# Row of maxima at partition 0, high query parts below it, two restack transfers per head, and a revised order of the middle units

### What does this kernel compute?

```python
# B, S, D, H, DH = 2, 1024, 256, 16, 64
q = (xq @ wq).reshape(b, sq, H, DH).transpose(0, 2, 1, 3)
k = (ctx @ wk).reshape(b, sk, H, DH).transpose(0, 2, 1, 3)
v = (ctx @ wv).reshape(b, sk, H, DH).transpose(0, 2, 1, 3)
scores = jnp.einsum('bhqd,bhkd->bhqk', q, k) / math.sqrt(DH)
attn = jax.nn.softmax(scores, axis=-1)
out = jnp.einsum('bhqk,bhkd->bhqd', attn, v)
...
x = mha(h1, h1, attn1_wq, attn1_wk, attn1_wv, attn1_wo, attn1_bo) + x      # self
x = mha(h2, context, attn2_wq, attn2_wk, attn2_wv, attn2_wo, attn2_bo) + x # cross
x = glu_ff(h3, ff_w1, ff_b1, ff_w2, ff_b2) + x
```

### What was edited?

In HB the low parts of the queries stay in the lower half's place and all four parts of ST are now copied as they lie into partitions 64 to 127; partitions 0 to 63 get the high parts of queries and keys, and the row of maxima and the row of ones move from partition 64 to partition 0. The separate copy of the high query parts (QD) goes, with the wait that kept it from being overwritten; the self-attention's restack takes two transfers per head where it took four. The order of SELF_UNIT and SELF_LAGS is new; FIRST_UNIT and LAST_UNIT stay. Cross-attention keeps four transfers.

```diff
-Q_HI, Q_LO, K_HI, K_LO = range(4)
+Q_LO, Q_HI, K_HI, K_LO = range(4)
...
 SELF_UNIT = (
...
-    ("max", 0, 1, 7), ("rest", 5), ("scores", 12), ("values", 3), ("projB", 0), ("rest", 6), ("scores", 13),
-    ("slot", 3), ("slot", 4), ("scores", 14), ("rest", 7), ("row", 0, 1), ("v", 1, 0), ("scores", 15),
-    ("values", 4), ("values", 5), ("scores", 16), ("normT1", 0), ("slot", 5), ("max", 1, 0, 0), ("max", 1, 0, 1),
...
+    ("max", 0, 1, 6), ("max", 0, 1, 7), ("scores", 12), ("projB", 0), ("rest", 6), ("scores", 13), ("slot", 3),
+    ("slot", 4), ("values", 3), ("row", 0, 1), ("rest", 7), ("scores", 14), ("v", 1, 0), ("scores", 15),
+    ("values", 4), ("values", 5), ("normT1", 0), ("slot", 5), ("max", 1, 0, 0), ("max", 1, 0, 1), ("scores", 16),
...
-    ("scores", 28), ("normT", 1), ("rest", 13), ("scores", 29), ("values", 12), ("lo", 1), ("rest", 14),
-    ("slot", 14), ("row", 1, 0), ("rest", 15), ("scores", 30), ("scores", 31), ("max", 1, 1, 0), ("max", 1, 1, 1),
-    ("values", 13), ("slot", 15), ("out", 0, 0), ("scores", 32), ("values", 14), ("max", 1, 1, 2), ("max", 1, 1, 3),
-    ("values", 15), ("scores", 33), ("slot", 16), ("out", 0, 1))
+    ("normT", 1), ("slot", 12), ("rest", 13), ("rest", 14), ("slot", 13), ("scores", 29), ("lo", 1), ("row", 1, 0),
+    ("values", 12), ("slot", 14), ("rest", 15), ("scores", 30), ("scores", 31), ("max", 1, 1, 0), ("max", 1, 1, 1),
+    ("slot", 15), ("out", 0, 0), ("values", 13), ("scores", 32), ("values", 14), ("slot", 16), ("max", 1, 1, 2),
+    ("max", 1, 1, 3), ("values", 15), ("scores", 33), ("out", 0, 1))
...
-SELF_LAGS = {"POOL": {"norm1": 1, "lo": 5, "rest": 1, "norm": 9},
-             "ACT": {"scores": -1, "row": -2, "hi": 5, "q": -1, "out": -1, "norm1": -8},
-             "DVE": {"rest": -4, "v": -1, "k": 2, "values": -2, "q": 1, "normT": -2, "proj": -2, "norm": -3}}
+SELF_LAGS = {"POOL": {"norm1": -1, "lo": 8, "rest": -1, "norm": 12},
+             "ACT": {"scores": -1, "row": 1, "hi": 6, "q": -2, "out": 1, "norm1": -8, "v": -2},
+             "DVE": {"rest": -4, "v": -6, "k": -4, "values": -2, "q": 1, "normT": -2, "proj": 1, "norm": -3}}
...
-        self.restack_dmas = 4
+        self.restack_dmas = 2 if self.kt > 1 else 4
...
-        QD = sb("query_copies", [P, 2, S], F16)
...
-                    moves = [(hb[0:DH, QS:QM + 1, :], queries(a, g, 0)[rows, :].unsqueeze(1).to_broadcast([DH, 2, S]))]
                     if ai == 0:
-                        moves += [(hb[0:DH, KH:KL + 1, :], ST[rows, K_HI:K_LO + 1, :]),
-                                  (hb[DH:P, QS:KH + 1:KH - QS, :], ST[rows, Q_LO:K_HI + 1, :]),
-                                  (QD[DH:P, h, :], ST[rows, Q_HI, :])]
-                        if g:
-                            sp.wait_ge(s.maxed, a.max_items * (2 * g - 1 + h))
+                        moves = [(hb[0:DH, QS:KH + 1:KH - QS, :], ST[rows, Q_HI:K_HI + 1, :]),
+                                 (hb[DH:P, :, :], ST[rows, :, :])]
...
-                        last = mm(m[:, HALF:2 * HALF], QD[DH:P, h, q], hb[DH:P, KH, HALF:2 * HALF], start=True, stop=True)
+                        last = mm(m[:, HALF:2 * HALF], hb[DH:P, QM, q], hb[DH:P, KH, HALF:2 * HALF], start=True, stop=True)
...
-                    act.dma_start(HB[DH:DH + 1, par, what[1], QM, t0 * P:S].rearrange("a (t q) -> a t q", t=TPB - t0),
+                    act.dma_start(HB[0:1, par, what[1], QM, t0 * P:S].rearrange("a (t q) -> a t q", t=TPB - t0),
...
-                        G.memset(HB[DH:P, par, h, part, :].bitcast(F32), 0.0).then_inc(cleared, 1)
+                        G.memset(HB[0:DH, par, h, part, :].bitcast(F32), 0.0).then_inc(cleared, 1)
...
-                        G.memset(HB[DH:DH + 1, par, h, KL, :], 1.0).then_inc(cleared, 1)
+                        G.memset(HB[0:1, par, h, KL, :], 1.0).then_inc(cleared, 1)
```

More of the change, by code:

```diff
@@ L85 @@
-    ("slot", 3), ("slot", 4), ("scores", 14), ("rest", 7), ("row", 0, 1), ("v", 1, 0), ("scores", 15),
-    ("values", 4), ("values", 5), ("scores", 16), ("normT1", 0), ("slot", 5), ("max", 1, 0, 0), ("max", 1, 0, 1),
-    ("scores", 17), ("hi1", 0), ("norm", 0), ("slot", 6), ("values", 6), ("v", 1, 1), ("rest", 8), ("scores", 18),
-    ("scores", 19), ("values", 7), ("max", 1, 0, 2), ("max", 1, 0, 3), ("normT", 0), ("slot", 7), ("slot", 8),
-    ("lo1", 0), ("rest", 9), ("norm1", 1), ("scores", 20), ("scores", 21), ("projA", 0), ("values", 8), ("hi", 0),
@@ L95 @@
-    ("slot", 14), ("row", 1, 0), ("rest", 15), ("scores", 30), ("scores", 31), ("max", 1, 1, 0), ("max", 1, 1, 1),
-    ("values", 13), ("slot", 15), ("out", 0, 0), ("scores", 32), ("values", 14), ("max", 1, 1, 2), ("max", 1, 1, 3),
-    ("values", 15), ("scores", 33), ("slot", 16), ("out", 0, 1))
+    ("rest", 0), ("scores", 2), ("max", 0, 1, 4), ("max", 0, 1, 5), ("scores", 3), ("q", 1, 0), ("slot", 0),
+    ("slot", 1), ("scores", 4), ("values", 0), ("rest", 1), ("scores", 5), ("q", 1, 1), ("slot", 2), ("rest", 2),
@@ new lines @@
+    ("values", 1), ("scores", 6), ("scores", 7), ("k", 1, 0), ("scores", 8), ("rest", 3), ("values", 2),
+    ("rest", 4), ("scores", 9), ("k", 1, 1), ("scores", 10), ("norm1", 0), ("scores", 11), ("rest", 5),
+    ("max", 0, 1, 6), ("max", 0, 1, 7), ("scores", 12), ("projB", 0), ("rest", 6), ("scores", 13), ("slot", 3),
+    ("slot", 4), ("values", 3), ("row", 0, 1), ("rest", 7), ("scores", 14), ("v", 1, 0), ("scores", 15),
+    ("values", 4), ("values", 5), ("normT1", 0), ("slot", 5), ("max", 1, 0, 0), ("max", 1, 0, 1), ("scores", 16),
@@ new lines @@
+    ("slot", 6), ("norm", 0), ("scores", 17), ("values", 6), ("scores", 18), ("rest", 8), ("v", 1, 1), ("hi1", 0),
+    ("scores", 19), ("values", 7), ("max", 1, 0, 2), ("max", 1, 0, 3), ("normT", 0), ("lo1", 0), ("projA", 0),
+    ("slot", 7), ("slot", 8), ("rest", 9), ("scores", 20), ("scores", 21), ("values", 8), ("hi", 0), ("norm1", 1),
+    ("scores", 22), ("rest", 10), ("scores", 23), ("max", 1, 0, 4), ("max", 1, 0, 5), ("hi1", 1), ("rest", 11),
+    ("projA", 1), ("projB", 1), ("rest", 12), ("normT1", 1), ("scores", 24), ("values", 9), ("scores", 25),
@@ new lines @@
+    ("max", 1, 0, 6), ("max", 1, 0, 7), ("lo", 0), ("slot", 9), ("norm", 1), ("scores", 26), ("slot", 10),
+    ("lo1", 1), ("values", 10), ("scores", 27), ("values", 11), ("scores", 28), ("slot", 11), ("hi", 1),
+    ("normT", 1), ("slot", 12), ("rest", 13), ("rest", 14), ("slot", 13), ("scores", 29), ("lo", 1), ("row", 1, 0),
+    ("values", 12), ("slot", 14), ("rest", 15), ("scores", 30), ("scores", 31), ("max", 1, 1, 0), ("max", 1, 1, 1),
+    ("slot", 15), ("out", 0, 0), ("values", 13), ("scores", 32), ("values", 14), ("slot", 16), ("max", 1, 1, 2),
@@ L597, in queries @@
         def queries(a, g, which):
-            r = which + (0 if a.kt > 1 else 2 * (g % 2))
-            return ST[:, r, :]
+            return ST[:, (Q_HI, Q_LO)[which] + (0 if a.kt > 1 else 2 * (g % 2)), :]
         def keys(a, g, which):
@@ L651, in restack @@
                     hb = HB[:, par, h, :, :]
-                    moves = [(hb[0:DH, QS:QM + 1, :], queries(a, g, 0)[rows, :].unsqueeze(1).to_broadcast([DH, 2, S]))]
                     if ai == 0:
-                        moves += [(hb[0:DH, KH:KL + 1, :], ST[rows, K_HI:K_LO + 1, :]),
-                                  (hb[DH:P, QS:KH + 1:KH - QS, :], ST[rows, Q_LO:K_HI + 1, :]),
-                                  (QD[DH:P, h, :], ST[rows, Q_HI, :])]
-                        if g:
-                            sp.wait_ge(s.maxed, a.max_items * (2 * g - 1 + h))
-                    else:
-                        moves += [(hb[0:DH, KH:KL + 1, 0:n], STk[rows, par, :, 0:n]),
-                                  (hb[DH:P, QS, :], queries(a, g, 1)[rows, :]),
-                                  (hb[DH:P, KH, 0:n], keys(a, g, 0)[rows, 0:n])]
+                        moves = [(hb[0:DH, QS:KH + 1:KH - QS, :], ST[rows, Q_HI:K_HI + 1, :]),
+                                 (hb[DH:P, :, :], ST[rows, :, :])]
+                    else:
+                        lo = 2 * (g % 2)
+                        moves = [(hb[0:DH, QS, :], queries(a, g, 0)[rows, :]),
+                                 (hb[DH:P, QS:QM + 1, :], ST[rows, lo:lo + 2, :]),
+                                 (hb[0:DH, KH, 0:n], keys(a, g, 0)[rows, 0:n]),
+                                 (hb[DH:P, KH:KL + 1, 0:n], STk[rows, par, :, 0:n])]
                     for dst, src in moves:
@@ L1189, in item @@
                     act.wait_ge(first_row, 1)
-                    act.dma_start(HB[DH:DH + 1, 0, 0, QM, 0:HALF].rearrange("a (t q) -> a t q", t=TPH),
+                    act.dma_start(HB[0:1, 0, 0, QM, 0:HALF].rearrange("a (t q) -> a t q", t=TPH),
                                   nmT[0:TPH, 2, :]).then_inc(first_loaded, 16)
```

### Where does the old version spend its time?

The page is one execution under the profiler, slowest core; times in us unless marked ns, Lnnn a source line. Parts: engine busy times, 40 slices in busy tenths (PEclk is TensorE's granted clock), DMA queues, the critical chain, the costliest instruction groups (busy, mean ns, idle before and its releaser), DMA issues.

```text
span 1171.3 us, 30607 instructions
## 1 busy us (share of the span) xinstructions
PE 1074.6 (92%) x12740; PEld 687.5 (59%) x12740; DVE 828.4 (71%) x1365; ACT 603.5 (52%) x1112; POOL 692.8 (59%) x641
## 2 busy tenths in 40 slices
PE   4689899999999999999999999899899979999996
PEld 1345555656656656656556566567677756756664
DVE  6577768667556567577685676858778876787887
ACT  3445455554454454454454545544445444258578
POOL 5657876766665667677676667446535633533433
PEclk9699999999999999999999999999999999999998
DMA  8340211220220202202202203123434253000001
GB/s 293 68 122 11 65 37 29 65 49 18 65 47 20 65 15 52 65 2 65 65 2 64 56 11 100 52 45 74 132 74 89 60 131 127 1 1 10 11 19 37
DMA packets 44414, 67.72 MB, mean 58 GB/s; under 512 B 11971, under 2 KB 22895, under 8 KB 44021
## 3 DMA queue, kind: packets, MB, share of 16 engines
q1 hardware_dynamic: 42973, 65.10, 22.3%
q10 hardware_dynamic: 1304, 0.66, 0.2%
HBM read 20.63 MB, written 2.10 MB: 19 GB/s over the span
## 4 chain that ended last, share of the span: by engine, by line
PE 67%; DVE 15%; DMA 7%; ACT 5%; issue 4%; POOL 1%; SPq 0%; ACTq 0%; DVEq 0%; POOLq 0%
PE outs L798 9%; PE scores L863 9%; PE scores L864 8%; PE outs L775 6%; DMA head_operands<-neg_max_rows 5%; DVE neg_max L1801 5%; PE scores L924 5%; PE outs L938 4%; PE outs L885 3%; PE outs L887 3%; PE outs L886 3%; PE mixed L820 2%; PE outs L808 2%; ACT exps L1205 2%; DVE exps_rest L1816 2%
## 5 line engine op out<-in xcount | busy, mean ns | idle before, releaser
L1531 POOL TENSOR_TENSOR exps_rest<-exps 128x1024 f16<-128x1024 f32 (+1 forms) x297 | 512.6, 1731 | 292.4 <-ACT exps L1205 292.0
L1205 ACT ACTIVATE exps<-scores 128x512 f32<-128x512 f32 (+1 forms) x576 | 322.1, 596 | 230.7 <-PE scores L864 207.4
L863 PE MATMUL scores<-head_operands 128*128 128x512 f16 (+1 forms) x576 | 220.1, 382 | 20.0 <-DMA head_operands<-neg_max_rows 18.0
L885 PE MATMUL outs<-values,exps 128*128 128x65 f16 (+1 forms) x2176 | 227.8, 193 | 0.9 <-POOL exps_rest L1531 0.8
L886 PE MATMUL outs<-values,exps 128*128 128x64 f16 (+1 forms) x2176 | 227.4, 192 | 0.0
L887 PE MATMUL outs<-values,exps_rest 128*128 128x65 f16 (+1 forms) x2176 | 227.0, 194 | 0.0
L885 PEld LDWEIGHTS outs<-values,exps 128*128 128x128 bf16 (+1 forms) x2176 | 201.5, 98 | 41.4 <-issue 11.7
L864 PE MATMUL scores<-head_operands 128*128 128x512 f16 (+1 forms) x576 | 219.3, 381 | 0.0
L886 PEld LDWEIGHTS outs<-values,exps 128*128 128x128 bf16 (+1 forms) x2176 | 201.2, 98 | 21.5
L887 PEld LDWEIGHTS outs<-values,exps_rest 128*128 128x128 f16 (+1 forms) x2176 | 201.1, 97 | 0.0
L1801 DVE TENSOR_REDUCE neg_max<-mixed 128x1 f32<-128x1024 f32 x128 | 155.6, 1216 | 52.2 <-PE mixed L821 51.6
(11 more groups left out here) (209 smaller groups left out, 1788.6 us busy)
## 6 DMA issues: line engine op xcount, KB each, us to landing
head_operands<-qk_pairs SPq DMA_DIRECT2D x128, 256.0 KB, 3.9
query_copies<-qk_pairs SPq DMA_DIRECT2D x32, 128.0 KB, 4.5
head_operands<-qk_pairs SPq DMA_DIRECT2D x32, 128.0 KB, 2.4
stage<-in_L_xcond_ff_w_dram SPq DMA_DIRECT2D x3, 1024.0 KB, 5.1
residual<-in_x_dram SPq DMA_DIRECT2D x4, 512.0 KB, 9.8
stage<-in_L_ffn_w_dram SPq DMA_DIRECT2D x2, 1024.0 KB, 4.9
head_operands<-in_x_dram SPq DMA_DIRECT2D x1, 2048.0 KB, 9.4
out_dram<-head_operands SPq DMA_DIRECT2D x16, 128.0 KB, 1.7
```

The source lines that it names most:

```text
L863: mm(o, kb[:, KH, :], hb[:, QS, :], start=True, stop=False)
L885: mm(o, eb[:, sl], vb[:, DH:VW], start=(kt == 0 and q == 0), stop=False, skip_group_check=True)
L1205: A(E[0:a.ks, c % RING, j * HALF:(j + 1) * HALF], score_bank(a, c, j), ACT.Exp, scale=SCALE).then_inc(s.exps, 1)
L1531: G.tensor_tensor(R[0:a.ks, c % RING, 0:n], e, e.bitcast(BF16).rearrange("p (n two) -> p n two", two=2)[:, :, 1], ALU.subtract).then_inc(s ...
```

### What were the times without the change?

| | |
|---|---|
| median of 3 runs | 1178.13 us (1175.37 to 1179.8) |
| profiled execution, its own time | 1173.22 us |
| its span in the profile | 1171.3 us |
| PE busy | 1074.6 us (92%) |
| DVE busy | 828.4 us (71%) |
| POOL busy | 692.8 us (59%) |
| ACT busy | 603.5 us (52%) |
| the chain that ended last, by engine | PE 67%, DVE 15%, DMA 7%, ACT 5%, issue 4% |
| PE busy in 279 to 323 us, one middle unit | 42.91 of 44.00 us |

### What was predicted before the run?

The prediction took TensorE to bound the middle units, so only its waits could be won back. With 11 us from the row and other terms at zero, 1178 - 11 = 1167 us, range 1157 to 1178 us.

### Did it help?

Change in run time: -0.67%.

The changed kernel takes 1168.33 us (median of 8 runs, 1162.83 to 1171.97) against 1177.47 us for the kernel before on the same chip (8 runs, 1170.99 to 1181.93). The ratio is 0.9933 with a 95% interval of 0.9904 to 0.9962, so it is faster by about 0.7%. The prediction had 1167 us.

The account below looks back on a forecast made before the run.

Parts of the forecast that it names:

- The row gets about 1.0 us more room per unit: Middle units: scores wait 13.7 us for the row of maxima; about 1.0 us more room per unit returns 11 us.
- ScalarE's copy ahead of the exponential: Middle units: the new lag puts the row's 0.14 us copy ahead of an exponential of 0.59 us on ScalarE.
- The output transposes' wait stays: Middle units: 8.9 us of output transposes waiting for VectorE stay, the order from score step 29 being nearly the same.
- The first unit's shorter wait for the restack is given back: First unit: the 4.7 us query copy wait shortens, but mostly returns as the values' projection waits for GpSimd's weights.
- Other shifts of order count as zero: Whole kernel: all other shifts of order were counted as zero.
- The strongest way to be slower: Both restacks ahead of the row: transfer 5 us instead of 3.13, 16 waits each 0.9 us longer, 1192 us; slower: 0.13.
- the restack lies off the path: Middle units: the restack with fewer transfers and bytes lies off TensorE's limiting path; the row's transfer is on it.

### Why was the prediction right, and where its steps were off?

The main cause of the gain is the earlier place of the row of maxima of a unit's second head. In the kernel before, with that one step moved ahead of one score step and its exponential and nothing else changed, the kernel took 1170.26 us, 0.9932 of the time before; the whole change has 0.9933. TensorE's waits for the row in the middle units fell from 13.7 us to 1.8 with the one step and to 4.6 with the whole change. Part of this came back as waits of the transposes of the maxima for VectorE, 2.3 us before, 7.5 with the one step and 6.7 with the whole change. In the middle units, from unit 1's row to unit 14's, the one step gained 6.8 us of the whole change's 10.4.

The prediction of 1167 us, measured 1168.33, named this cause. That the number came so close is in part luck: it counted on more from the row than came back, and left out gains and losses that nearly cancelled. Its steps:

- *The row gets about 1.0 us more room per unit and 11 of its 13.7 us of waits come back.* Right in its mechanism, high in its size: 13.7 - 4.6 = 9.1 us came back in the profile, and 4.4 of them went into the wait for the maxima. The room itself was about as forecast: TensorE asks for the row 3.9 us behind its issue where it asked 2.8 us behind it, on average by the trace. But the step took the row's transfer to stay at 3.13 us. It took 4.01 and 4.25 us in the units where it was read, and so used up much of the room.
- *ScalarE's copy ahead of the exponential is worth that exponential, 0.59 us.* Too small. With the copy alone put back behind it the kernel took 1213.16 us, 1.0295 of the time before. The waits rise from 4.6 to 32.0 us, some 2 us per unit: the row not only goes out later, its transfer then takes 4.93 and 5.00 us where it took 4.01 and 4.25. And behind nine of the waits the granted clock halves for 3.4 us, some 15 us in all by estimate.
- *The output transposes' wait stays.* Right: 8.9 us before, 8.2 after.
- *The first unit's shorter wait for the restack is given back.* Right for that wait: 4.7 us became 4.0, and the wait for GpSimd's weights behind it rose from 1.9 to 2.5.
- *Other shifts of order count as zero.* Wrong several times, in opposite directions: besides the 4.4 us of waits for the maxima, these. The lags also act on the first unit, where the transposes of the maxima came to wait 4.3 us for VectorE; with the old lags in that unit alone the kernel took 1164.33 us, 0.9871 of the time before, so about 4 us by the medians were lost there. On the other side, waits of the middle units that it did not count fell as well, as that for VectorE's q and k parts from 3.4 to 0.5 us. And the cost of a long wait was counted without the clock: in the kernel before, one unit had a row wait of 2.5 us and then 3.4 us at half clock, and took 47.75 us from row to row where its neighbour took 44.06. The kernel after has no lower clock in 102 to 752 us.
- *The strongest way to be slower: both heads' restacks stand in front of the row's transfer.* This happened, though another step held that the restack lies off the path. With the layout alone, in the old order, the row took 4.0 to 5.0 us and the kernel 1195.19 us, 1.0153 of the time before: 11.5 us of added waits, and the rest lower clock. The new order has the room that hides most of it. Putting the wait between the heads back brought that layout to 1.0054, so the removed wait is part of the delay. In that run the row landed in 3.2 to 3.4 us in most units where head 1's restack starts 0.7 us ahead of it, and in 4.8 to 5.4 us where it starts 1.0 to 2.1 us ahead. Whether the size of the new transfers adds to this is open.

The layout by itself is no gain. In the new order it may pay a little: the new order with the old layout took 1172.67 us (0.9956 of before), with 6.3 us of waits for the query copy that the layout removes and 0.8 us for the row. With the new layout the same order took 1168.33 us (0.9933). The two intervals, 0.9926 to 0.9986 and 0.9904 to 0.9962, overlap, so this part is not shown.

### What carries over to other kernels?

A small transfer whose landing TensorE waits for is worth more attention than the large ones beside it: look at what stands in front of its issue on every engine, and at which bulk transfers are under way when it goes out. A wait that seems to protect only a buffer can also keep bulk traffic behind a small urgent transfer, so when it goes, give the urgent transfer more room in the same change. Lags that hold for all units should be looked at in the first and last unit too.

### What did the runs show of the hardware?

The row's 2 KB transfer on ScalarE's queue took 3.1 to 5.8 us in the chains shown, by what SyncE's queue had under way: where no restack was near, its last packet ended 1.36 us after the issue (median). The Trainium skill ("DMA: Bandwidth & Descriptors", section "Queues, rings and completion order") says that each DMA engine takes turns between queues, a packet at a time; by that the row would not wait for the whole restack. The times here fit a wait for part of it, but no run shows the turns.

Long waits for one transfer cost clock as well. In the kernel before, the busy times by stretch show it:

```profile
302.90:347.00 44.10, 43.00 (x591) 26.99 (x588) 28.36 (x35) 22.12 (x42) 28.41 (x16) 1.00 0.20 44
...
349.00:353.80 4.80, 2.31 (x37) 1.19 (x34) 0.76 (x2) 0.69 (x2) 1.89 (x1) 1.00 0.96 219
353.80:357.20 3.40, 3.40 (x45) 3.32 (x43) 1.93 (x2) 0.60 (x1) 1.89 (x1) 0.50 0.05 13
```

The row was on its way from 346.99 to 352.22 us. In 349 to 353.8 us the DMA engines were 96% busy at 219 GB/s and TensorE worked for 2.31 of 4.80 us; then the clock stood at 0.50, 1.2 GHz, for 3.4 us of full work. The Trainium skill ("TensorE: Matmul & The Clock Gate", section "HAM oscillation — how this bites in real kernels") tells of waits for a transfer that lower the clock at each repetition; the traces agree in part: in the run with the row's copy put back, nine such stretches stand behind the waits for the row, but not every wait has one, and in the kernel after, with its longest wait for the row at 1.7 us, there is none in the middle units.
